# Router and expert weights split pair by pair, attention normalized inside its own loop, and both causal masks added by TensorE

**Profiler page.** One profiled execution on the slowest core, in us unless ns is written; L12 is line 12 of the kernel. 1 busy time (PEld: TensorE's weight loads), 2 busy tenths in 40 slices (PEclk: granted clock), 3 DMA queues, 4 the chain that ended last, 5 costly groups with the idle time before them and its releaser, 6 DMA issues. The chain is left out here.

```text
span 4481.0 us, 113320 instructions
## 1 busy us (share of the span) xinstructions
PE 3915.5 (87%) x44278; PEld 3150.5 (70%) x44278; DVE 3110.9 (69%) x5419; ACT 1897.1 (42%) x4462; POOL 2209.0 (49%) x2483
## 2 busy tenths in 40 slices
PE   4889889889888988998988986999995888699999
PEld 3677777777777777777777764788883444588887
DVE  3778888878878888778877775655554553556565
ACT  2555555555555555555555542232221332222232
POOL 0566666666666666666666662434432111244342
PEclk8899999999999999999999998999996997799999
DMA  1000000000000000000000002222210000222321
GB/s 44 2 11 12 2 12 11 2 12 12 7 7 11 12 2 12 11 2 12 12 2 11 2 2 63 86 76 88 73 50 20 1 1 1 69 86 74 89 74 62
DMA packets 61293, 127.53 MB, mean 28 GB/s; under 512 B 12376, under 2 KB 17368, under 8 KB 58592
## 3 DMA queue, kind: packets, MB, share of 16 engines
q1 hardware_dynamic: 60768, 120.29, 8.8%
HBM read 117.09 MB, written 3.16 MB: 27 GB/s over the span
## 5 line engine op out<-in xcount | busy, mean ns | idle before, releaser
L1522 POOL TENSOR_TENSOR f_il<-f_a,f_ih 128x512 fp32r<-128x512 f32 x264 | 342.0, 1297 | 787.4 <-ACT f_ih L1442 787.4
L835 DVE SCALAR_TENSOR_TENSOR a_bank<-d_raw,d_tabk,a_bank 128x512 f32<-128x512 f32 x768 | 567.8, 746 | 36.8 <-ACT a_bank L738 18.6
L1481 ACT ACTIVATE f_th<-f_bank 128x512 f32<-128x512 f32 x264 | 157.8, 598 | 804.3 <-PE f_bank L228 804.3
L1564 DVE SCALAR_TENSOR_TENSOR f_a<-f_th,f_bank 128x512 f32<-128x512 f32 x264 | 181.3, 687 | 402.7 <-ACT f_th L1481 402.7
L228 PE MATMUL f_bank<-f_xh,f_guh 128*128 128x512 f32 x1024 | 415.9, 406 | 0.0
L228 PE MATMUL f_bank<-f_xl,f_guh 128*128 128x512 f32 x1024 | 412.2, 403 | 0.0
L228 PE MATMUL f_bank<-f_xh,f_gul 128*128 128x512 f32 x1024 | 409.8, 400 | 0.0
L730 ACT ACTIVATE d_raw<-a_bank 128x512 f32<-128x512 f32 x256 | 153.2, 598 | 475.5 <-PE a_bank L228 470.9
L1403 PE MATMUL f_bank<-f_dph,f_ih 128*128 128x256 f32 x1024 | 292.1, 285 | 29.6 <-POOL f_il L1522 29.6
L1403 PE MATMUL f_bank<-f_dph,f_il 128*128 128x256 f32 x1024 | 292.7, 286 | 0.0
L1403 PE MATMUL f_bank<-f_dpl,f_ih 128*128 128x256 f32 x1024 | 292.4, 286 | 0.0
(11 more groups left out here) (304 smaller groups left out, 11632.4 us busy)
## 6 DMA issues: line engine op xcount, KB each, us to landing
f_wb<-f_held SPq DMA_DIRECT2D x512, 128.0 KB, 3.0
f_gur<-in_gu SPq DMA_DIRECT2D x16, 1024.0 KB, 6.2
a_wr<-in_w SPq DMA_DIRECT2D x16, 768.0 KB, 4.4
f_dpr<-in_dp SPq DMA_DIRECT2D x16, 512.0 KB, 7.8
a_wor<-in_wout SPq DMA_DIRECT2D x16, 256.0 KB, 4.6
x<-in_x SPq DMA_DIRECT2D x1, 2048.0 KB, 8.3
f_wb<-f_held SPq DMA_DIRECT2D x8, 256.0 KB, 4.2
out_x<-x SPq DMA_DIRECT2D x1, 2048.0 KB, 7.5
```

The source lines that it names most:

```text
L835: m = nc.vector.scalar_tensor_tensor(y, raw[:, blk, :, j - 1:j - 1 + P], tap(s.par, blk, j - 1), y, ALU.mult, ALU.add)
L1481: nc.scalar.activation(th[:, u.n % 2, :], bank[u.n % 2][:, :], ACT.Tanh, scale=0.5).then_inc(M["th"].handle, 1)
L1522: nc.gpsimd.tensor_tensor(il[:, u.n % 3, :], a3[:, u.n % 2, :], ih[:, u.n % 3, :].bitcast(F32), ALU.subtract).then_inc(M["il"].handle, 1)
L1564: nc.vector.scalar_tensor_tensor(a1[:, two, :], th[:, two, :], 1.0, bank[two][:, :], ALU.add, ALU.mult).then_inc(M["a1"].handle, 1)
```

**Old kernel.**

| what | value |
|---|---|
| median of 3 runs | 4491.38 us (4481.29 to 4501.97) |
| profiled execution: its time, its span | 4482.72 us, 4481.0 us |
| busy over the span: PE, DVE, ACT, POOL | 87%, 69%, 42%, 49% |
| mean granted TensorE clock | 0.948 of full |
| mask add on VectorE (L1921), 128 times | 431 ns each |
| corner zeroed on GpSimd (L1895), 128 times | 406 ns each, 317.6 us idle before them |
| first and last scores matmul of attn_b | 3418.0 us, 3775.5 us |
| GpSimd split of a group's `gul`, of its `dpl` (L1491) | 4812 ns, 2692 ns |
| PE busy in 2700 to 2850 us, in three windows of 50 us (start of the first ffn) | 26.26, 37.15, 42.18 us |
| PE busy in 3800 to 3950 us, the same (start of the second) | 31.54, 31.60, 42.17 us |
| f16 matmul, 128x128, in the delta rule | 219 ns in the records |
| transposes' idle time in attn_b's normalizing block, waiting for the normalized tiles (L201) | 18.1 us |

**Reference program.**

```python
x = x + attn_a(layernorm(x))      # gated delta rule, 16 key heads, 32 value heads
x = x + ffn(layernorm(x))         # 64 experts, top 8, and a gated shared expert
x = x + attn_b(layernorm(x))      # causal softmax attention, 16 heads of 16
x = x + ffn(layernorm(x))         # the same weights again

def attn_b(x):                    # x: 4 x 512 x 256
    q, k, v = x @ wq.T + bq, x @ wk.T + bk, x @ wv.T + bv     # in 16 heads
    scores = where(causal, einsum('bhqd,bhkd->bhqk', q, k) / 4, -inf)
    return einsum('bhqk,bhkd->bhqd', softmax(scores), v) @ wo.T + bo

def ffn(x):                       # 2048 tokens x 256
    logits = x @ gate_w.T
    W = softmax of the top 8 logits, scattered to 64 columns
    gate, up = x @ gu_w (per expert, 64 + 64 columns)
    out = sum over experts of (silu(gate) * up * W) @ dp_w.T
    return out + sigmoid(x @ sh_gate1_w.T) * shared_expert(x)
```

**Modification.** In both ffn layers a group of weights is split pair by pair: four small instructions per array, each put in front of one unit, where one large one stood. The order strings are new, the turned weights and late transposes get a second PSUM bank, and the load of group 1 is later.

```diff
-        spare = bank[4]
+        spare, turnb = bank[4], bank[5]
+        split_at = {first_of[g - 1] + (9 if g == 1 else LAG + 1) + p: (g, p) for g in range(1, GROUPS) for p in range(GPAIRS)}
...
-        PE_ORDER = """T0 T1 L0 T2 T3 B0 U0 L1 B1 U1 W0 U2 T4 T5 L2 U3 B2 W1 U4 U5 T6 T7 L3 B3 U6 U7 W2 U8 U9 U10 U11 W3"""
+        PE_ORDER = """T0 T1 T2 L0 B0 T3 U0 L1 W0 B1 U1 T4 T5 U2 W1 L2 U3 T6 U4 T7 U5 B2 L3 U6 B3 W2 U7 U8 U9 W3"""
-        SYNC_ORDER = """t0 g1 t1 U0 U1 w0 U2 t2 U3 U4 U5 w1 t3 U6 U7 U8 U9 U10 U11 w2 U12 U13 U14 U15 w3"""
+        SYNC_ORDER = """t0 U0 t1 U1 w0 U2 U3 U4 t2 U5 U6 g1 w1 U7 U8 U9 w2 U10 t3 U11 w3"""
...
-                def split_group(g):
-                    lo(gul[:, g % 2], gur[:, :, :, :], guh[:, g % 2], "g_hi", g, 1)
-                    lo(dpl[:, g % 2], dpr[:, :, :], dph[:, g % 2], "g_hi", g, 2)
+                def split_pair(g, p):
+                    lo(gul[:, g % 2, :, :, cols_of(p)], gur[:, :, :, cols_of(p)], guh[:, g % 2, :, :, cols_of(p)],
+                       "g_hi", g, 2 * p + 1)
+                    lo(dpl[:, g % 2, p, :], dpr[:, p, :], dph[:, g % 2, p, :], "g_hi", g, 2 * p + 2)
...
-                        for g in range(1, GROUPS):
-                            if u.n == first_of[g - 1] + (10 if g == 1 else LAG + 1):
-                                split_group(g)
+                        if u.n in split_at:
+                            split_pair(*split_at[u.n])
```

```diff
-        norm_transpose(nc, "nb_", core, core.x, TILES, xh, xl, [pbank, mbank], (loads, split_hi, split_lo))
...
+        SLOTS, LATE = UNITS_B + 5, 2
+        pair_at = {NGRP * (g // 2 - 1) + 1 + g % 2: g for g in range(2, TILES // 2)}
...
+                def mask(n, i):
+
+                    t = CHUNKS - 1 - i // 2
+                    for j in range(PAIR):
+                        m = nc.tensor.matmul(sbank[:, j, t * P:(t + 1) * P], core.ident_b, causal_b[:, :], start=False, stop=True)
+                    m.then_inc(S["s_mm"], 1)
+
+                def mask_turned():
+
+                    for j in range(PAIR):
+                        m = nc.tensor.matmul(tbank[:, j, 0:P], causal_b[:, :], core.ident_b, start=False, stop=True)
+                    m.then_inc(S["t_mm"], 1)
...
-                    if s < UNITS_B:
-                        project_q(s)
-                    if 2 <= s < UNITS_B + 2:
-                        maxima(s - 2)
-                    if 3 <= s < UNITS_B + 3:
-                        values(s - 3, 2)
                     for i in range(ITER):
                         a = scores(s - 1, i) if 1 <= s < UNITS_B + 1 else []
-                        d = turned(s - 2, i) if 2 <= s < UNITS_B + 2 else []
+                        n, it = (s - 2, i - LATE) if i >= LATE else (s - 3, i + ITER - LATE)
+                        d = turned(n, it) if 0 <= n < UNITS_B else []
                         for j in range(PAIR):
                             if a:
-                                m = nc.tensor.matmul(*a[j], start=True, stop=True)
-                                if j == PAIR - 1:
-                                    m.then_inc(S["s_mm"], 1)
+                                nc.tensor.matmul(*a[j], start=True, stop=False)
                             if d:
-                                m = nc.tensor.matmul(*d[j], start=True, stop=True)
-                                if j == PAIR - 1:
-                                    m.then_inc(S["t_mm"], 1)
-                        if i == 0 and s < UNITS_B:
-                            project_k(s)
+                                nc.tensor.matmul(*d[j], start=True, stop=False)
+                        if a:
+                            mask(s - 1, i)
+                        if d:
+                            mask_turned()
+                        if i == 0 and 2 <= s < UNITS_B + 2:
+                            maxima(s - 2)
+                        if i == 0 and 3 <= s < UNITS_B + 3:
+                            values(s - 3, 2)
+                        if i == 1 and s < UNITS_B:
+                            project_q(s)
...
+                        if i == 3 and s < UNITS_B:
+                            project_k(s)
...
-                            own = sbank[:, :, t * P:(t + 1) * P]
-                            nc.vector.tensor_tensor(own, own, causal[:, :].unsqueeze(1).broadcast_to([P, PAIR, P]), ALU.add
-                                                    ).then_inc(S["masked"], 1)
-                            dve.wait_ge(S["masked"], ITER * n + i + 1)
```

More of the change, by code:

```diff
@@ L1207, in ffn @@
         LAG = 2
+        IRING = LAG + 1
         units = unit_stream()
@@ L1255, in course @@
                 yield "U", str(n)
-        SYNC_ORDER = """t0 g1 t1 U0 U1 w0 U2 t2 U3 U4 U5 w1 t3 U6 U7 U8 U9 U10 U11 w2 U12 U13 U14 U15 w3"""
+        SYNC_ORDER = """t0 U0 t1 U1 w0 U2 U3 U4 t2 U5 U6 g1 w1 U7 U8 U9 w2 U10 t3 U11 w3"""
         def wb_count(n, b):
             return 16 * sum(1 if u.group < 0 else 2 for u in units[:n + 1] if u.n % RINGW == b)
-        SPARE = [w for w in PE_ORDER.split() if w[0] in "LBW" or w in ("T4", "T5", "T6", "T7")]
+        SPARE = [w for w in PE_ORDER.split() if w[0] in "LB"]
+        TURNB = [w for w in PE_ORDER.split() if w[0] == "W" or w in ("T4", "T5", "T6", "T7")]
         SPARE_READERS = {"T": (("x_lo", 1),), "L": (("lt_ready", 1), ("gate_ready", 1)), "B": (("lg_ready", 1),),
@@ L1267, in spare_free @@
         def spare_free(pe, item):
-            at = SPARE.index(item)
+            line = SPARE if item in SPARE else TURNB
+            at = line.index(item)
             if at:
-                kind, k = SPARE[at - 1][0], int(SPARE[at - 1][1:])
+                kind, k = line[at - 1][0], int(line[at - 1][1:])
                 for mark, _ in SPARE_READERS[kind]:
                     M[mark].wait(pe, k)
-        turn_bank = lambda g: spare if g >= 4 else bank[6 + g % 2]
+        turn_bank = lambda g: turnb if g >= 4 else bank[6 + g % 2]
         pair_cols = lambda a, g: a[:, :, g * 2 * P:(g + 1) * 2 * P].rearrange("p k (t n) -> p t k n", t=2)
@@ L1376, in up @@
                     else:
-                        M["g_lo"].wait(pe, u.group, 1)
+                        M["g_lo"].wait(pe, u.group, 2 * u.pair + 1)
                     w = slice(u.pair * P, (u.pair + 1) * P)
@@ L1392, in down @@
                     else:
-                        M["g_lo"].wait(pe, u.group, 2)
+                        M["g_lo"].wait(pe, u.group, 2 * u.pair + 2)
                     if u.n == 0:
@@ L1446, in _ @@
                         split_small()
-                    elif kind == "h" and k == "g":
-                        split_group(0)
+                    elif kind == "g":
+                        split_pair(0, int(k))
                     elif kind == "h":
@@ L1508, in _ @@
                                                 ).then_inc(M["rstd"].handle, 1)
-                    elif kind == "l" and k == "s":
+                    elif kind == "l":
                         lo(rwl[:, :, :], rw[:, :, :], rwh[:, :, :], "small_hi", 0, 1)
@@ L1512, in _ @@
                         lo(dwl[:, :], dw[:, :], dwh[:, :], "small_hi", 0, 3)
-                    elif kind == "l":
-                        split_group(0)
+                    elif kind == "g":
+                        split_pair(0, int(k))
                     else:
                         u = units[int(k)]
-                        for g in range(1, GROUPS):
-                            if u.n == first_of[g - 1] + (10 if g == 1 else LAG + 1):
-                                split_group(g)
+                        if u.n in split_at:
+                            split_pair(*split_at[u.n])
                         M["ih"].wait(pool, u.n)
-                        M["dn"].wait(pool, u.n - 3)
-                        nc.gpsimd.tensor_tensor(il[:, u.n % 3, :], a3[:, u.n % 2, :], ih[:, u.n % 3, :].bitcast(F32), ALU.subtract
+                        M["dn"].wait(pool, u.n - IRING)
+                        nc.gpsimd.tensor_tensor(il[:, u.n % IRING, :], a3[:, u.n % 2, :], ih[:, u.n % IRING, :].bitcast(F32), ALU.subtract
                                                 ).then_inc(M["il"].handle, 1)
@@ L1647, in attn_b @@
         brow = sb("brow", [P, 2, HID])
-        causal = sb("causal", [P, P])
+        causal, causal_b = sb("causal", [P, P]), sb("causal_b", [P, P], BF16)
         sel = sb("sel", [P, QGRP])
@@ L1691, in attn_b, with _, turn @@
         span_of = lambda i: SPAN[i // 2]
-        SLOTS = UNITS_B + 5
+        SLOTS, LATE = UNITS_B + 5, 2
         LAST_V = lambda b: 2 * (b + 1)
+        pair_at = {NGRP * (g // 2 - 1) + 1 + g % 2: g for g in range(2, TILES // 2)}
+        turn_bank = lambda g: mbank if g == 1 else pbank
+        pair_cols = lambda a, g: a[:, :, g * 2 * P:(g + 1) * 2 * P].rearrange("p k (t n) -> p t k n", t=2)
+        turned4 = lambda b_: b_[:, :].rearrange("p (t k n) -> p t k n", t=2, k=KT)
         with nc.Block() as block:
+            @block.sync
+            def _(sp):
```

(133 more changed lines are left out.)

51 lines of the change are left out of this document (27 added, 24 removed).

**Forecast.** TensorE was taken to bound the running ffn layers, a TensorE-VectorE loop attention B, with TensorE becoming its bound after the change. The terms 5 - 14 - 18 - 14 = -41 us gave 4450 us, range 4408 to 4492.

**Effect.** The kernel now needs 3.2% less time.

The changed kernel takes 4347.81 us (median of 4, 4338.64 to 4351.92) against 4491.27 us before, a ratio of 0.9677 with a 95% interval of 0.9649 to 0.9705.

What follows compares the result with a forecast made beforehand.

Steps and rivals of the forecast that it cites:

- Splitting the expert weights in pieces: Both ffn layers: pieces of about 1.9 us instead of whole-group splits of 7.5 us on GpSimd should save some 18 us.
- the window that the prediction took for the bound: Running ffn layers: TensorE busy 98.12 of 100 us, read as the kernel being bound by TensorE there.
- The new orders in the layers' starts: Starts of both ffn layers: new order and second bank bring first expert units forward about 7 us each, 14 together.
- Normalizing four tiles ahead of the attention loop instead of sixteen: Ahead of the attention loop: less normalizing there lets the loop begin about 14 us earlier.
- The attention loop: Attention B: TensorE becomes the bound and eats the gain; slots of 22 to 24 us, +5 us over 16 slots.
- unequal spans: Attention slots: turned-score spans of 512 paired with 384 or 128; a set lasts as its longest, about 1.2 us more per slot.
- the slot's start: Attention slots: the start no longer waits for the maxima, which gives back about 1.9 us.
- The masks' price: Attention loop: four mask matmuls per iteration cost TensorE some 0.25 us, 2 us per slot.
- The strongest way to a slower kernel: Attention loop: mask matmuls drain overlapping row groups, projections lie behind; slot 27 us, time 4525 us; slower overall given 0.09.

**Why the prediction was wrong.**

The direction was right and the size was not: 41 us were forecast and 143.5 came. The main cause of the outcome is that TensorE stands still for much less time in the two ffn layers, and with that does less of its work at half clock: 53.7 and 54.2 us of the gain lie in them, 35.3 in the attention. Splitting the weights in pieces alone gave 48.1 us, the new orders, with a second PSUM bank and a later load, 61.6.

- **Splitting the expert weights in pieces** was priced at 18 us, out of 29.6 us for which TensorE was idle ahead of the product back (the last product of a unit, which needs the low half of the intermediate that GpSimd makes). With the pieces alone the kernel took 4440.15 us for 4488.26, 48.1 us less. The mechanism (a split of 7.5 us on GpSimd delays the low half) was right; the term was mis-sized twice. The idle time that went was 27.9 us and not 18, and the term held idle time alone. A gap of 1.77 us was followed by matmuls of 0.63 us for 0.39, at 1.2 GHz for 2.4, until about 5 us behind it. That cost 1.5 us more, and it came behind 11 of the 14 splits in the two layers. Without gaps the layer runs at a granted clock of 1.00 and TensorE busy in 50.00 of 50 us; the window that the prediction took for the bound, busy in 98.12 of 100 us at 0.98, was an average over full speed and these falls. The Trainium skill ("TensorE: Matmul & The Clock Gate", section "HAM oscillation — how this bites in real kernels") tells of a kernel that pays the clock's return at each of its waits. The trace agrees that it is paid again at each fall; the waits here, of 1.77 us, are shorter than those of that kernel, and behind three of the 14 the clock did not fall.
- **The new orders in the layers' starts** were priced at 14 us, 7 a layer, as a guess from one window in which TensorE was half idle. With the orders, the second bank, the later load and the pieces of group 0 alone the kernel took 4426.68 us, 61.6 less. This is the step that missed most. The first 124 us of a layer before, up to unit 14 (a unit is a pair of experts on 512 tokens), held 35.8 us of idle TensorE (123.70 - 87.91) at a granted clock of 0.82; the same 407 matmuls now take 94.8 us with 15.7 us idle (94.80 - 79.12) at 0.87. So 20.1 us of a layer are idle time, and 8.8 us are the same work done faster.
- **Which wait held the starts** the prediction had not asked. Moving the load of group 1 behind the broadcast for unit 6 gave 11.1 us (4477.15 for 4488.26 us), the second PSUM bank alone none that can be measured (4488.36 for 4492.77 us), both 16.4 (4476.39 us). Four engines walk their lists in order, and in these traces a wait that is taken away on one of them comes up again at the next entries of the list; with the lists themselves new, the 61.6 us came. The new lists with one bank were not run, so what the bank is worth inside them stays open.
- **Normalizing four tiles ahead of the attention loop instead of sixteen** was priced at 14 us, with no row behind the figure. From the first statistics to the first scores it was 51.5 us and is 28.2: 23.3 us. TensorE was busy for 23.12 us of that before and is for 11.41, so half of the gain is work of its that no longer stands there, the transposes of twelve tiles being in the loop now, and half is idle time.
- **The attention loop** was forecast to lose 5 us, TensorE being filled by the masks (2 us a slot) and by unequal spans (1.2), with 1.9 given back at the slot's start. Those terms make 1.3 us a slot and so 21 us, not the 5 of the forecast. From the first to the last scores it was 357.5 us and is 344.7: 12.8 us gained, 21.5 us a slot ((3696.7 - 3352.0) / 16) for the 22 to 24 forecast. The masks' price was right: four take 0.23 us, estimated 0.25. What failed is the room that TensorE had for them. The prediction took it from a window in which TensorE was busy for 43.74 of 50 us; over the whole loop it was busy for 287.69 of 358, with 70 us idle or 4.4 a slot, more than the 3.2 us of new work. In the changed kernel it is busy for 320.86 of 345 us: 33 us more of work and 46 us less of idle time. The granted clock over the loop went from 0.88 to 0.96 with it; how much of the 12.8 us is the clock's was not separated. With the old masks put back into the new slots the kernel took 4348.29 us for 4347.81, the loop 348.2 us and its clock was 0.93. So the forecast that TensorE's time eats what VectorE saves holds for the masks by themselves, and most of the loop's gain is the new slots'. How much of it is the late turned scores and how much the start of the slot was not tried. That matmuls in different row groups of the array run side by side is stated in the Trainium skill ("TensorE: Matmul & The Clock Gate", section "Part 3: Packing small matmuls — row/col tiling"); the trace agrees, the four of a set start within 0.02 us (3501.43 to 3501.45).

The strongest way to a slower kernel, mask matmuls that drain the overlapping sets until a slot takes 27 us, did not come: 0.12 us pass from the first mask pair to the second, and the next matmul starts 0.11 us behind that.

**What to carry to other kernels.**

Where TensorE is the bound, price each gap in its work by the gap and by the slower matmuls behind it, read from the windows just after it: here gaps of 1.77 us were in most cases followed by another 1.5 us lost to the clock, and the idle time was 27.9 of the 48.1 us gained. Read how much room an engine has over the whole stage, not in its fullest window: here 43.74 of 50 us against 287.69 of 358. A large instruction on a helper engine that sits in the same in-order list as the critical small ones can be cut into pieces and spread over many units: here that paid although the pieces took 2.5 us a pair, more in all than the 7.5 us of the whole, and GpSimd was busy for only half of the span. In a start woven from several in-order lists, taking one wait away gave 11.1 us and none, the rearranged lists 61.6; measure the stage as a whole before it is priced.

**What was not expected of the hardware.**

A stop of TensorE of 1.77 us was followed by a fall of its granted clock from full to half, about 1 us after work had begun again and for about 3 us. It did not always come so: of the 14 steps that the split groups cost in the two ffn layers, three cost only 2.1 us, and the windows of the kernel before around one of them show the same idle time, 0.85 + 0.93 us, at full clock (window, its width, busy time of PE, PEld, DVE, ACT and POOL, granted clock, DMA share, GB/s):

```profile
3100.00:3105.00 5.00, 4.15 (x24) 3.25 (x22) 3.69 (x4) 1.12 (x2) 5.00 (x3) 1.00 0.13 50
3105.00:3110.00 5.00, 4.07 (x23) 3.60 (x24) 3.24 (x4) 0.92 (x2) 2.12 (x2) 1.00 0.12 44
```

And four bf16 mask matmuls of 128 x 128 behind a set of overlapping fp32 matmuls of 32 rows cost 0.23 us in all, from the first of them to the next matmul.
